# Graph convolution: column numbers for the picks in PSUM, and z summed in place in PSUM

### What is the reference?

```python
h = jnp.maximum(_layernorm(x, axis=-1), 0.0)
x = x + _L0_gnn_ref(h, edge_weight, src, dst)      # three hops: segment_sum(h[src] * weight, dst)
h = jnp.maximum(_layernorm(x, axis=-1), 0.0)
# _L1_gnn_ref:
z = jnp.concatenate([x[dst], x[src], edge_attr], axis=-1)
msg = jax.nn.sigmoid(z @ Wf + bf) * jax.nn.softplus(z @ Ws + bs)
agg = jax.ops.segment_sum(msg, dst, num_segments=x.shape[0])
h = agg + x
return jax.nn.relu(h @ Wm + bm)
```

### Which lines change?

In the convolution the column numbers that `make_picks` compares are read from a copy in a PSUM bank (`iota_conv`) and not from SBUF. To free that bank, the fifth tile of the message sums of both places goes to one bank, in two different quarters of it (`conv_sums`), and TensorE's fifth matmul waits until the additions of the group before are done. z is no longer stored in SBUF: `edge_sum` adds in place in PSUM, and ScalarE's absolute value and VectorE's two log sums read z there. The place of z in PSUM is therefore released to TensorE (`z_read`) just before `messages`, and not right after `edge_sum`. The hops are unchanged.

```diff
@@ -141,7 +141,7 @@
 
         G1 = GROUP * P
         in_group = scratch[:, 0:4 * G1].rearrange("p (n j c) -> p n j c", n=4, j=GROUP)
-        zs, e, lg = [in_group[:, 0], in_group[:, 1]], in_group[:, 2], in_group[:, 3]
+        e, lg = in_group[:, 2], in_group[:, 3]
         pick_t = scratch[:, 4 * G1:5 * G1].bitcast(BF16).rearrange("p (s j c) -> p s j c", s=2, j=GROUP)
         rows = first_dst[:, 2 * BATCH * FEAT + 3 * BP // 2:2 * BATCH * FEAT + 3 * BP // 2 + G1].bitcast(BF16).rearrange(
             "p (s e) -> p s e", s=2)
@@ -158,6 +158,8 @@
         psum = ctx.enter_context(nc.psum_tensor("psum", [P, 8 * 512], F32))
         iota_ps = psum[:, 3072 + BP:3072 + BP + P]
         ps_sums = [psum[:, a:a + G1].rearrange("p (j c) -> p j c", j=GROUP) for a in (0, 1024, 2048)]
+        conv_sums = [[psum[:, a:a + P] for a in (*range(0, 512, P), 512)], [psum[:, a:a + P] for a in (*range(1024, 1536, P), 640)]]
+        iota_conv = psum[:, 1536:1536 + P]
         ps_z = [psum[:, a:a + G1].rearrange("p (j c) -> p j c", j=GROUP) for a in (2048, 3072)]
         ps_rows = psum[:, 0:TROWS * P].rearrange("p (c e) -> p c e", c=TROWS)
         ps_a = [psum[:, a:a + BP].rearrange("p (m c) -> p m c", m=BATCH) for a in (0, 1024)]
@@ -621,7 +623,7 @@
             def log_terms(g, s):
 
                 act.wait_ge(z_ready, g + 1)
-                nc.scalar.activation(e, zs[s], ACT.Abs).then_inc(act_steps, 1)
+                nc.scalar.activation(e, ps_z[s], ACT.Abs).then_inc(act_steps, 1)
                 act.wait_ge(act_steps, g * 2 + 1)
                 nc.scalar.activation(e, e, ACT.Exp, scale=-1.0).then_inc(act_steps, 1)
                 act.wait_ge(act_steps, g * 2 + 2)
@@ -790,7 +792,9 @@
                 pe.wait_ge(pick_ready, g * GROUP + (PHASE0 + GROUP))
                 pe.wait_ge(sums_added, g * GROUP + (PHASE0 + CREDIT - GROUP))
                 for j in range(GROUP):
-                    pe.matmul(ps_sums[s][0:FEAT, j, :], msg[:, s, j, 0:FEAT], pick[:, o % GROUPS_IN_BODY, j, :],
+                    if j == GROUP - 1:
+                        pe.wait_ge(sums_added, g * GROUP + (PHASE0 + CREDIT))
+                    pe.matmul(conv_sums[s][j][0:FEAT], msg[:, s, j, 0:FEAT], pick[:, o % GROUPS_IN_BODY, j, :],
                               start=True, stop=True).then_inc(sums_ready, 1)
 
             def conv_step(i, o):
@@ -940,7 +944,7 @@
                 for j in range(GROUP):
                     dve.wait_ge(sums_added, n0 + (CREDIT + j))
                     to = acc[0:height, bass.ds(ranks[j], P)]
-                    v.tensor_tensor(to, to, ps_sum[0:height, j, :], ALU.add).then_inc(sums_added, 1)
+                    v.tensor_tensor(to, to, ps_sum[j][0:height], ALU.add).then_inc(sums_added, 1)
 
             def make_spread(n, k, s):
 
@@ -956,7 +960,7 @@
                 ranks = load_bases(g)
                 if not isinstance(i, int) or g + 2 < GROUPS:
                     make_picks(g + 2, (q + 2) % GROUPS_IN_BODY, iota_ps)
-                add_sums(hop * TILES + g * GROUP, ranks, FEAT + 1, ps_sums[q % SLOTS])
+                add_sums(hop * TILES + g * GROUP, ranks, FEAT + 1, [ps_sums[q % SLOTS][:, j, :] for j in range(GROUP)])
 
             dve.wait_ge(rel_copied, len(chunks))
             step(v.tensor_copy(iota_ps, iota[:, :]))
@@ -1034,10 +1038,9 @@
                 for j in range(GROUP):
                     dve.wait_ge(gather_done[q * GROUP + j],
                                 i * (16 * CONV_BODY // GROUPS_IN_BODY) + 16 * (o // GROUPS_IN_BODY + HOPS * ROUNDS + 1))
-                v.tensor_tensor(zs[o % 2], ps_z[o % 2], gathered[:, q * GROUP:(q + 1) * GROUP, :], ALU.add).then_inc(z_ready, 1)
+                v.tensor_tensor(ps_z[o % 2], ps_z[o % 2], gathered[:, q * GROUP:(q + 1) * GROUP, :], ALU.add).then_inc(z_ready, 1)
                 dve.wait_ge(z_ready, g + 1)
                 dve.sem_inc(slot_free, GROUP)
-                dve.sem_inc(z_read, 1)
 
             def log_sums(g, z):
 
@@ -1050,6 +1053,7 @@
             def messages(g, s):
                 dve.wait_ge(gate_ready, g + 1)
                 dve.wait_ge(soft_ready, g + 1)
+                dve.sem_inc(z_read, 1)
                 v.tensor_tensor(msg[:, s, :, 0:FEAT], lg[:, :, 0:FEAT], lg[:, :, FEAT:F2], ALU.mult).then_inc(msg_ready, 1)
 
             def turn_pick(g, s, loads):
@@ -1064,18 +1068,19 @@
                 g = i * CONV_BODY + o
                 if looped or g:
                     ranks = load_bases(g - 1)
-                log_sums(g, zs[o % 2])
+                log_sums(g, ps_z[o % 2])
                 if looped or g + 1 < GROUPS:
                     edge_sum(i, o + 1)
                 messages(g, o % 2)
                 if looped or g + 3 < GROUPS:
-                    make_picks(g + 3, (o + 3) % GROUPS_IN_BODY, iota[:, :])
+                    make_picks(g + 3, (o + 3) % GROUPS_IN_BODY, iota_conv)
                     turn_pick(g + 3, (o + 3) % 2, i * (CONV_BODY // 2) + ((o + 3) // 2 + 1))
                 if looped or g:
-                    add_sums(g * GROUP + (HOPS * TILES - GROUP), ranks, FEAT, ps_sums[(o - 1) % 2])
-
+                    add_sums(g * GROUP + (HOPS * TILES - GROUP), ranks, FEAT, conv_sums[(o - 1) % 2])
+
+            step(v.tensor_copy(iota_conv, iota[:, :]))
             for g in range(3):
-                make_picks(g, g, iota[:, :])
+                make_picks(g, g, iota_conv)
             turn_pick(0, 0, 1)
             turn_pick(1, 1, 1)
             edge_sum(0, 0)
@@ -1086,7 +1091,7 @@
                     conv_step(i, o)
             for o in TAIL:
                 conv_step(CONV_ROUNDS, o)
-            add_sums((GROUPS - 1) * GROUP + HOPS * TILES, load_bases(GROUPS - 1), FEAT, ps_sums[(GROUPS - 1) % 2])
+            add_sums((GROUPS - 1) * GROUP + HOPS * TILES, load_bases(GROUPS - 1), FEAT, conv_sums[(GROUPS - 1) % 2])
 
             dve.wait_ge(sums_added, (HOPS + 1) * TILES + CREDIT)
```

### What did one profiled run look like?

How to read it: one execution, slowest core, us unless ns; L and a number is a source line. 1 busy time by engine, 2 the same in 40 slices (tenths; PEclk the granted TensorE clock), 3 DMA queues, 4 the chain that set the end, 5 groups by cost and what they waited for, 6 DMA issues and landing times.

```text
span 16482.1 us, 246267 instructions
## 1 busy us (share of the span) xinstructions
PE 9549.3 (58%) x42773; PEld 5532.6 (34%) x42773; DVE 7361.8 (45%) x18684; ACT 5536.2 (34%) x16598; POOL 12287.1 (75%) x12870
## 2 busy tenths in 40 slices
PE   4555555555555555555555555555566666666667
PEld 2222222223222222222322222222255555655556
DVE  4333333333333333333333333333357666666666
ACT  2333333333333333333333333333324444444443
POOL 6777777776777777777677777777767777777776
PEclk5555555555555555555555555555558888888888
DMA  2111111111111111111111111111136666666664
GB/s 58 26 26 26 26 26 26 26 26 30 26 26 26 26 26 26 26 26 26 30 26 26 26 26 26 26 26 26 26 99 166 164 165 163 164 164 163 162 164 126
DMA packets 1072889, 1028.00 MB, mean 62 GB/s; under 512 B 352686, under 2 KB 848334, under 8 KB 1071948
## 3 DMA queue, kind: packets, MB, share of 16 engines
q0 software_dynamic: 403424, 516.30, 15.1%
q1 hardware_dynamic: 668720, 504.52, 10.9%
q10 hardware_dynamic: 416, 4.43, 0.1%
HBM read 987.28 MB, written 36.87 MB: 62 GB/s over the span
## 4 chain that ended last, share of the span: by engine, by line
POOL 68%; issue 24%; DVE 2%; PE 2%; POOLq 2%; DMA 1%; DVEq 0%; ACT 0%; SPq 0%; ACTq 0%
POOL gathered L428 68%; DMA gathered<-src_table,idx 1%; PE psum L718 1%; POOLq L434 0%; POOLq L449 0%; DVE scratch L1037 0%; POOLq L433 0%; DVE acc L943 0%; POOLq L435 0%; POOL first_dst L428 0%; DMA xs<-x 0%; DVEq L930 0%; DMA first_dst<-h_table,node_idx 0%; PE psum L710 0%; PE psum L824 0%
## 5 line engine op out<-in xcount | busy, mean ns | idle before, releaser
L428 POOL DMA_INDIRECT gathered<-h_table,idx x9375 | 8957.1, 955 | 2956.1 <-issue 2889.5
L703 PE MATMUL psum<-pick,msg 128*65 128x128 f32 x18750 | 6410.4, 445 | 5427.4 <-ACT msg L560 5231.3
L943 DVE TENSOR_TENSOR acc<-acc,psum 65x128 f32 (+1 forms) x12500 | 3530.0, 282 | 6654.6 <-PE psum L703 5325.9
L560 ACT ACTIVATE msg<-gathered,w 128x64 f32<-128x64 f32 x9375 | 3264.5, 348 | 8085.1 <-DMA gathered<-h_table,idx 8084.8
L703 PEld LDWEIGHTS psum<-pick,msg 128*65 128x65 f32 x18750 | 2763.8, 209 | 9073.4 <-issue 7221.8
L428 POOL DMA_INDIRECT gathered<-src_table,idx x3125 | 3133.5, 1003 | 954.3 <-issue 939.7
L925 DVE TENSOR_TENSOR pick<-psum,rel 128x640 f32<-128x640 f32 x1875 | 1545.8, 825 | 1262.4 <-issue 1261.7
L793 PE MATMUL psum<-pick,msg 128*64 128x128 f32 x6250 | 959.9, 309 | 1087.4 <-DVE msg L1053 1086.3
L784 PE MATMUL psum<-w_edge,attr 128*128 128x128 f32 x6250 | 1586.8, 340 | 0.0
L782 PE MATMUL psum<-w,scratch 128*128 128x128 bf16 x9375 | 1187.5, 243 | 269.2 <-DMA w<-dst_by_rank 263.0
L793 PEld LDWEIGHTS psum<-pick,msg 128*64 128x64 f32 x6250 | 787.3, 155 | 1199.4 <-issue 1179.1
(11 more groups left out here) (125 smaller groups left out, 2507.5 us busy)
## 6 DMA issues: line engine op xcount, KB each, us to landing
w<-dst_by_rank SPq DMA_DIRECT2D x3125, 96.0 KB
gathered<-h_table,idx POOLq DMA_INDIRECT x9375
first_dst<-rel_rows SPq DMA_DIRECT2D x625, 160.0 KB
gathered<-src_table,idx POOLq DMA_INDIRECT x3125
attr<-attr_t SPq DMA_DIRECT2D x625, 80.0 KB
dst_by_rank<-first_dst SPq DMA_DIRECT2D x15, 672.0 KB, 3.2
h_table<-h SPq DMA_DIRECT2D x42, 224.0 KB
h_table<-h SPq DMA_DIRECT2D x4, 1568.0 KB
```

The source lines that it names most:

```text
L428: pool.indirect_dma_start(out=out_ap, out_offset=None, in_=table, in_offset=bass.IndirectOffsetOnAxis(ap=index, axis=0)).then_inc(done, 16)
L560: nc.scalar.activation(msg[:, q % SLOTS, j, 0:FEAT], gathered[:, k, 0:FEAT], ACT.Copy, scale=w[:, bass.ds(t + j, 1)]).then_inc(slot_free, 1)
L703: pe.matmul(ps_sums[q % SLOTS][0:FEAT + 1, j, :], msg[:, q % SLOTS, j, :], pick[:, q, j, :], start=True, stop=True).then_inc(sums_ready, 1)
L943: v.tensor_tensor(to, to, ps_sum[0:height, j, :], ALU.add).then_inc(sums_added, 1)
```

### How fast was the old version?

| what | value |
|---|---|
| time, median of 3 runs | 16495.65 us (16491.26 to 16530.9) |
| the profiled execution, its own time | 16483.92 us |
| its span | 16482.1 us |
| busy share of the span: GpSimd, TensorE, VectorE, ScalarE | 75%, 58%, 45%, 34% |
| convolution, 13700 to 14700 us: GpSimd, VectorE, TensorE, ScalarE busy | 766.3, 692.1, 672.4, 424.9 us |
| granted clock of TensorE there | 0.87 |
| chain that ended last, over the span | gathers on GpSimd (L428) 68%, issue 24% |

### Faster or slower?

Change in run time: -0.55%.

| | before | after |
|---|---|---|
| time, median of 5 runs each | 16499.66 us (16491.26 to 16530.9) | 16427.65 us (16401.09 to 16434.95) |
| span of the profiled execution | 16482.1 us | 16399.3 us |
| first start to last start of the convolution's gathers | 4084.9 us | 3989.9 us |

The ratio of the times is 0.9945, 95% interval 0.9934 to 0.9956: 0.55% faster; the two medians by themselves differ by 72.0 us, or 0.44%. The profiled execution after took 16401.09 us, the lowest of its five. The convolution's stretch is worked out from the first and last start of the gathers on `src_table`. It is 95.0 us shorter in the profiled executions; the part ahead of it, which the change leaves alone, was 12.4 us longer in the one after (12300.3 against 12287.9 us).

What follows compares the result with a forecast made beforehand. GpSimd was taken to set the convolution's pace, with VectorE close behind. Gathers 0.037 us shorter, 116 us over 3125 of them, less a tenth lost after loop ends, gave 16,390 us, in a range of 16,335 to 16,490 us.

Steps and rivals of the forecast that it cites:

- That the gather was longer than it must be, and why: Convolution gathers: one beginning during VectorE's picks, with two SBUF operands, took 1.11 us; during the z sum, 0.96 us.
- The size of it: Convolution gathers: about 0.965 us each, 0.037 us less, 116 us over 3125 gathers.
- That a tenth of the gain, 12 us, would be lost after loop ends: Convolution: the gain takes 0.19 us a group of VectorE's 0.31 us slack, so a tenth is lost after loop ends.
- That the added waits fit: TensorE's products, now starting about with the messages, take 2.39 us at full pace, within 4.25 us before the next z sum.
- The way to the slower side: Half-clock products run 0.53 us beyond the window; VectorE's 6.22 us becomes 6.75 us, kernel about 16,635 us; slower: 0.10.

### Why was the prediction right, and 38 us too low?

It said 16,390 us in a range of 16,335 to 16,490 us; the kernel took 16427.65 us.

The main cause, outright: in the convolution GpSimd's gathers follow each other with only 0.305 us of issue between two, and a gather that begins while VectorE runs an operation with two operands in SBUF waits until that operation is nearly over. The change gives the picks and the log sums one operand in PSUM, and gathers within them stopped waiting. The mean gather fell from 1.003 to 0.972 us, 3125 of them by 94.9 us, while the idle time between them stayed at 954 us; the stretch from the convolution's first gather to its last shrank by 95.0 us. The 441 gathers that began within the picks cost 119.8 us of waiting before, and 285 cost 0.4 us after, while the 563 and 809 that began within VectorE's z sum and its additions, which had an operand in PSUM all along, cost nothing even before. The Trainium skill, SBUF — State Buffer, section Who interferes with whom, states that a VectorE instruction with two SBUF inputs contends with a GpSimd instruction that reads SBUF, and one with at most one SBUF input outside the 2-port modes does not. These traces agree: 119.8 us of waiting within the picks with two inputs in SBUF, 0.4 us with one.

- **That the gather was longer than it must be, and why: right.** With only z summed in PSUM and the picks reading their numbers from SBUF, gathers within the picks still waited 101.8 us in all. With only the picks' numbers in PSUM they waited not at all, but those within the first log sum waited 29.9 us. With the product of messages, which keeps two operands in SBUF under the change, also given an operand in PSUM, the mean gather became 0.958 us and the kernel took 16373.57 us.
- **The size of it, "about 0.965 us, 0.037 us less, ... 116 us": the term that was mis-sized.** Above the 0.955 us of an undisturbed gather it leaves 0.010 us a gather, or 31 us in all, for everything that still delays gathers, and gives no working for that. The mean of 0.972 us left 54 us. The product of messages alone made 48.2 us of it, against 9.7 us before: 295 gathers began within it in place of 178, and earlier in it (0.33 us of it left on average in place of 0.18). The order of a step is fixed, and so gathers do not fall on it by chance: once VectorE and GpSimd keep another distance, they meet another operation. A part of what the picks gave up went to the product.
- **That a tenth of the gain, 12 us, would be lost after loop ends, because VectorE keeps less slack: wrong, and on the other side.** GpSimd waited 21.0 us in all for free places in `gathered` in place of 9.7 us, but its whole idle time before the gathers is 954.4 us against 954.3 us.
- **That the added waits fit: right.** TensorE's products waited 590 us in 2000 us for the release of z and still ended 2.3 us (median) before VectorE's next z sum. With these waits alone the kernel took 16472.56 us, 24 us less than before (ratio 0.9979, 0.9970 to 0.9988): not slower, and faster by something that the prediction did not have, since the gathers then began later in the picks (77.0 us of waiting against 119.8 us).
- **The way to the slower side, products that at half clock take twice 2.39 us and hold up z by 0.53 us: did not come, but it was close.** At half clock the products took 4.45 us and not 4.78, and they had about 4.7 us and not 4.25: z is released before the product of messages, and the 4.25 us had been counted from the picks behind it. So they ended 0.24 us or more before the z sum also in the 60 groups where they took 4.4 us or more. VectorE's z sum waited 9.4 us for TensorE in the whole convolution, all of it in the first three groups.
- **The rest of the 38 us.** In the convolution the two errors of size partly cancel, which is luck: 104 us were forecast net and 95 us came, so 9 us of the 38 lie there. Another 4 us come from the starting time, 16495.65 us where the five runs before have a median of 16499.66. In the profiled execution after, the part ahead of the convolution, which the change leaves alone, took 12 us longer; and the medians differ by 72 us where the profiled executions differ by 83 us. The cause of these last two, some 23 us, is open: over the profiled executions of all six kernels the convolution's first gather began at 12282.4 to 12319.9 us, 38 us apart.

What the operands are worth by themselves can't be had by adding up. The stretch of the convolution's gathers shrank by 56.9 us with the picks' part alone, 32.1 us with z's part alone, 38.1 us with the waits alone, and 95.0 us with all of the change. Each moves the places where gathers and VectorE meet, and the first two hold one of the two waits each.

### What carries over to other kernels?

Where GpSimd issues transfers without a break and sets the pace, compare its mean with its median instruction: here a mean above the median (1.003 against 0.956 us) was time to be had, and the timeline showed which VectorE operation each long one began in. Give such an operation one operand in PSUM, and do it for all of them: here the one that remained was met more often than before (295 times for 178). A change of waits alone moved this kernel by 0.2%, so undo each part by itself before its gain is put down to it.

### What did the runs show that was not expected?

- The wait is one-sided in size. A gather that begins within the picks, with both of their operands in SBUF, waits for what is left of them but about 0.13 us: before the change, with 0.2 to 0.3 us left it took 1.103 us on average, with 0.6 to 0.7 us left 1.484 us. VectorE lost little to gathers in such operations: the picks took 816 to 878 ns, median 818, though gathers ran through most of the convolution. The Trainium skill, SBUF — State Buffer, section SBUF: two separate sides, has whoever starts first hold the shared ports for the whole instruction, while the other fully blocks. The gathers' waits agree but for those 0.13 us; a picks operation, log sum or product that met a gather at its start was held 0.08 us at most in any of the six kernels, not for the rest of the gather's 0.95 us.
- The comparison of column numbers with one row (`turn_pick`, in bf16, with one tensor operand in SBUF) delays gathers too, and gathers delay it. In the kernel with the product's operand in PSUM, 76 gathers that began with 0.2 to 0.3 us of it left took 1.078 us on average, and nearly all of that kernel's excess, 10.2 us, lies there. In the changed kernel it takes 377 ns (median), but those that began 0.49 to 0.70 us after a gather's start all ended 1.10 us after that start, so they took up to 0.24 us longer; those that began less than 0.48 us after it were not held.
- The undisturbed gather differs a little between executions: its median was 0.955 to 0.958 us, and the hops, 9375 gathers that no part of the change touches (8951.0 to 8979.2 us busy), ended sooner or later with it.
